# Moving stages of the second layer's FFN by one slot, and splitting the first load counter, in a two-layer gated cross-attention kernel

### What is the reference?

```python
x = x + tanh(g_xattn[0]) * attention(layernorm(x), ctx)          # 16 heads of 16, softmax over 375 keys
x = x + tanh(g_ffn[0])   * moe_top2(layernorm(x))                # 8 experts, 256 -> 1024 -> 256, relu
x = x + tanh(g_xattn[1]) * attention_top32(layernorm(x), ctx)    # softmax over the 32 highest scores of each row
# layer 1 FFN: sigmoid routing to 4 of 16 experts of 64 hidden units each
p = sigmoid(layernorm(x) @ expert_sel.T); top 4, divided by their sum
h = relu(layernorm(x) @ keys)                                    # 112 x (16*64)
x = x + tanh(g_ffn[1]) * ((h * p) @ values) * route_scale
```

### What was edited?

Layer 1: XN goes from slot 10 to 11, KEYS0 and SEL from 11 to 12, KEYS1 from 12 to 13, HWT0 from slot 0 to 1, HWT1 from 1 to 2, VAL from 2 to 3, K0 from 12 to 11; the last batch gets one more slot for VAL. Layer 0: the preparation of the first batch takes K0 before LN2Q. The key weights and their bias get a semaphore of their own and are loaded first, with the first rows between them; TensorE and ScalarE wait for these two alone at the beginning, and all engines that need the other first loads wait for them at layer 0's slot 9 of the preparation. One empty event before the expert work of the second group is dropped (REST_R).

```diff
 PLAN = (
...
-    {0: ("Q1", "HWT0"), 1: ("HWT1", "K1"), 2: ("XB", "VAL"), 7: ("O", "V01"), 8: ("LN1F", "V2"), 9: ("LN2F",),
-     10: ("XN", "LN1Q"), 11: ("KEYS0", "SEL", "LN2Q"), 12: ("KEYS1", "K0", "XQ"), 13: ("PICK", "Q0", "BO", "BOX")},
+    {0: ("Q1",), 1: ("HWT0", "K1"), 2: ("HWT1","XB"), 3: ("VAL",), 7: ("O", "V01"), 8: ("LN1F", "V2"), 9: ("LN2F",),
+     10: ("LN1Q",), 11: ("XN", "K0", "LN2Q"), 12: ("KEYS0", "SEL", "XQ"), 13: ("KEYS1", "PICK", "Q0", "BO", "BOX")},
 )
-PREP_SLOTS = ((4, 5, 8, 9, 10, 12, 13), (10, 11, 12, 13))
+PREP_SLOTS = ((4, 12, 5, 8, 9, 10, 13), (10, 11, 12, 13))
-REST_B, REST_R = 1, (11, 1, 1)
+REST_B, REST_R = 1, (11, 0, 1)
...
+    def settles(self):
+        return self.at[0] == (-1, 9)
...
-        for slot in range(SLOTS if n == BATCH else (RANKED + 1, 3)[layer]):
+        for slot in range(SLOTS if n == BATCH else (RANKED + 1, 4)[layer]):
...
             sp.dma_start(ctxT[0][:], io["ctxT"][0]).then_inc(ctx_landed[0], 16)
-            for k in "kv":
-                load(0, w[0, k][:], io[f"w{k}0"])
-            load(0, bias[0, "k"][:], io["bk0"])
+            sp.dma_start(w[0, "k"][:], io["wk0"]).then_inc(wk_landed, 16)
             sp.dma_start(X[:, 0, :], io["x"][:, 0, :]).then_inc(x0_landed, 16)
-            for k in "qo":
+            sp.dma_start(bias[0, "k"][:], io["bk0"]).then_inc(wk_landed, 16)
+            for k in "qvo":
                 load(0, w[0, k][:], io[f"w{k}0"])
...
                 if step.begins(0):
+                    pe.wait_ge(wk_landed, 32)
+                if step.settles():
                     pe.wait_ge(w0_landed, 16 * N_FIRST)
...
-            act.wait_ge(w0_landed, 16 * N_FIRST)
-            act.activation(tgates[:], gates[:], ACT.Tanh).then_inc(gates_ready, 1)
+            act.wait_ge(wk_landed, 32)
...
+                if step.settles():
+                    act.wait_ge(w0_landed, 16 * N_FIRST)
+                    act.activation(tgates[:], gates[:], ACT.Tanh).then_inc(gates_ready, 1)
...
-            dve.wait_ge(w0_landed, 16 * N_FIRST)
-            fold_bq(0)
-            dve.wait_ge(gates_ready, 1)
-            dve.tensor_tensor(groute[:], tgates[:, 3:4], route[:], ALU.mult)
             dve.wait_ge(x0_landed, 16)
...
+                if step.settles():
+                    dve.wait_ge(w0_landed, 16 * N_FIRST)
+                    fold_bq(0)
+                    dve.wait_ge(gates_ready, 1)
+                    dve.tensor_tensor(groute[:], tgates[:, 3:4], route[:], ALU.mult)
...
-N_FIRST = 4 + 3 + 1 + 2 + 2 + 1
+N_FIRST = 3 + 2 + 1 + 2 + 2 + 1
```

More of the change, by code:

```diff
@@ L455, in build @@
         x0_landed = sem("x0_landed")
+        wk_landed = sem("wk_landed")
         xr_landed = sem("xr_landed")
```

### What did one profiled run look like?

How to read it: one execution, slowest core, us unless ns; L and a number is a source line. 1 busy time by engine, 2 the same in 40 slices (tenths; PEclk the granted TensorE clock), 3 DMA queues, 4 the chain that set the end, 5 groups by cost and what they waited for, 6 DMA issues and landing times.

```text
span 1745.4 us, 30954 instructions
## 1 busy us (share of the span) xinstructions
PE 1397.2 (80%) x9750; PEld 1025.4 (59%) x9750; DVE 1174.7 (67%) x3585; ACT 927.8 (53%) x3110; POOL 981.3 (56%) x1432
## 2 busy tenths in 40 slices
PE   5999859999797769998898876758999865667665
PEld 3666537888464547777676645436887643444443
DVE  2344421000346987588887779998778999999993
ACT  4787745444376646555545554434655544444441
POOL 4777763221665676554554676556545665555552
PEclk8999989999788879998898988878999877777788
DMA  6000035786100313463344100033674100000000
GB/s 220 10 19 19 31 129 182 260 271 227 44 10 10 112 41 121 134 214 114 129 132 139 33 17 12 4 117 110 217 238 147 54 23 3 10 12 4 10 4 6
DMA packets 56934, 156.62 MB, mean 90 GB/s; under 512 B 14946, under 2 KB 36052, under 8 KB 43604
## 3 DMA queue, kind: packets, MB, share of 16 engines
q1 hardware_dynamic: 53700, 147.30, 25.5%
q0 software_dynamic: 3072, 7.34, 1.4%
HBM read 140.20 MB, written 14.42 MB: 89 GB/s over the span
## 4 chain that ended last, share of the span: by engine, by line
PE 38%; DVE 29%; POOL 14%; issue 8%; ACT 5%; POOLq 4%; DVEq 2%; DMA 0%; ACTq 0%
DVE rest L1162 13%; PE mb L808 9%; PE mb L801 8%; DVE tops L1170 8%; POOL etile L1004 6%; PE sc L654 4%; PE tb L663 3%; POOL rden L1011 2%; POOLq L1012 2%; PE mb L715 2%; PE mb L709 2%; DVE tops L1149 2%; DVE tops L1150 1%; PE mb L677 1%; PE sc L808 1%
## 5 line engine op out<-in xcount | busy, mean ns | idle before, releaser
L1004 POOL TENSOR_TENSOR etile<-etile,rden 128x375 f32<-128x375 f32 x448 | 355.2, 814 | 56.8 <-issue 30.1
L1162 DVE MATCH_REPLACE8 rest<-tops,rest 128x375 f32<-128x375 f32 x672 | 353.0, 533 | 0.0
L1170 DVE MAX8 tops<-rest 128x8 f32<-128x375 f32 x672 | 332.9, 537 | 0.0
L1030 POOL TENSOR_TENSOR etile<-etile,rest 128x375 f32<-128x375 f32 x224 | 216.6, 989 | 196.5 <-DVE rest L1162 196.4
L663 PEld LDWEIGHTS tb<-ident,etile 128*125 128x125 f32 x1344 | 201.0, 208 | 163.2 <-issue 129.9
L663 PE MATMUL tb<-ident,etile 128*125 128x128 f32 x1344 | 263.4, 318 | 28.6 <-ACT pT L874 20.1
L874 ACT ACTIVATE pT<-tb 125x384 f32<-125x384 f32 x448 | 212.9, 497 | 71.2 <-PE tb L663 70.7
L1146 DVE TENSOR_REDUCE top<-sc 128x2 f32<-128x750 f32 x112 | 104.5, 935 | 186.7 <-PE sc L654 185.3
L654 PE MATMUL sc<-kT,qs 32*128 32x375 f32 x512 | 132.4, 596 | 82.6 <-ACT etile L847 34.4
L844 ACT ACTIVATE etile<-sc,negm 128x375 f32<-128x375 f32 x224 | 128.4, 590 | 93.2 <-POOL negm L999 92.7
L847 ACT ACTIVATE etile<-sc,negm 128x375 f32<-128x375 f32 x224 | 128.5, 574 | 92.2 <-POOL negm L999 91.0
(11 more groups left out here) (228 smaller groups left out, 2461.7 us busy)
## 6 DMA issues: line engine op xcount, KB each, us to landing
w<-in_w SPq DMA_DIRECT2D x100, 1024.0 KB, 5.1
ctxT<-in_ctxT SPq DMA_DIRECT2D x32, 375.0 KB, 3.0
b<-in_b SPq DMA_DIRECT2D x50, 128.0 KB, 4.3
xrow<-tile_rows SPq DMA_DIRECT2D x50, 128.0 KB, 4.4
tile_out<-yrow SPq DMA_DIRECT2D x50, 128.0 KB, 5.0
tile_rows<-w SPq DMA_DIRECT2D x3, 768.0 KB, 12.8
out_x<-out_row SPq DMA_DIRECT2D x16, 112.0 KB, 1.9
X<-in_x SPq DMA_DIRECT2D x1, 1680.0 KB, 10.3
```

Source lines behind the costliest of these rows:

```text
L1004: pool.tensor_tensor(e[:], e[:], rden[layer][:, s:s + 1].broadcast_to([P, KEYS]), ALU.mult)\
L1030: pool.tensor_tensor(e[:], e[:], rest[(g + i) % RESTS][:], ALU.subtract)
L1162: ins = dve.match_replace(z[:], top[:, 8 * r:8 * r + 8], z[:] if r else e[:], 0.0)
L1170: linked(dve.max(tops[:, s + i, 8 * r + 8:8 * r + 16], rest[(g + i) % RESTS][:]))
```

### How fast was the old version?

| | |
|---|---|
| median of 3 runs | 1738.11 us (1732.89 to 1742.95) |
| the profiled execution, its span | 1747.2 us, 1745.4 us |
| TensorE busy (matmul) | 1397.2 us, 80% |
| VectorE busy | 1174.7 us, 67% |
| ScalarE busy | 927.8 us, 53% |
| GpSimd busy | 981.3 us, 56% |
| granted TensorE clock, mean | 0.882 |
| chain that ended last, by engine | PE 38%, DVE 29%, POOL 14%, issue 8%, ACT 5% |

### Faster or slower?

The edit saved 1.6% of the run time.

After the change the kernel takes 1711.01 us (median of 4 runs, 1707.98 to 1718.29); before it took 1740.53 us (4 runs beside them, 1732.89 to 1744.91). The ratio is 0.984 with a 95% interval of 0.9804 to 0.9877: 29.5 us less, 1.6%. The profiled execution has a span of 1712.2 us at a mean granted TensorE clock of 0.893, against 1745.4 us at 0.882; so the two traces differ by 33.2 us, somewhat more than the medians.

A forecast was written before the change was run, and what follows sets the result against it. The prediction took load waits to bound the first 22 us, and VectorE's selection or TensorE's queue the layer 1 slots. Its terms, 5 + 7 - 1 = 11 us, took 1738 to 1727 us, range 1712 to 1741.

The forecast's parts named there:

- Direction, faster by over 0.5%: Whole kernel: faster by over 0.5% was given chance 0.53, within 0.5% 0.37, slower 0.10.
- The start, 5 us: First 22 us: norm, K and transposes no longer wait for all 13 counted loads; about 5 of 9.98 us go.
- Handed on whole: Layer 0 runs alone in this order until layer 1 begins, so the start's gain of about 5 us should last undiminished.
- The waits for the hidden row: Layer 1 slot 0: moving the transposes one slot later returns a fifth of TensorE's 34.3 us of waits, about 7 us.
- most of that wait: Layer 1: one slot later takes most of the 34.3 us wait for the routed hidden row off TensorE.
- Nothing can come back where VectorE paces: From 1500 to 1600 us VectorE is busy 97.00 us of 100, TensorE 68.58, so no time can be regained there.
- The charge of 1 us for the later Q: Layer 1 slot 13: the second key product now stands ahead of Q, whose copies scores await; costs 1 us.
- the strongest way to slower: Later Q delays first scores of 15 batches by 1 us each beyond freed waits, work shifting to fuller slots; about 1750 us.
- At the end the chain is the same: End of the kernel: the chain of the last batch stays as before; no term in the sum.

### Why the prediction missed the size

**The main cause.** The gain is from taking the first half of the transposes of the routed hidden row (HWT0) out of slot 0 of layer 1, where it stood in TensorE's queue between Q's second half and the expert unit. With HWT0, the second half (HWT1) and the product behind them (VAL) one slot later, and nothing else edited, the kernel took 1720.18 us against 1743.19 us, ratio 0.9856 (0.9821 to 0.9891); with all of layer 1's stages moved, 1720.75 against 1739.82 us. With HWT0 left in slot 0 and only HWT1 and VAL moved it took 1735.72 us, ratio 0.997 (0.9937 to 1.0002). That is 15.5 us above the kernel with all three moved, on the same chip, with ranges that do not overlap. The generator also starts one expert tile's up product two steps earlier in both, so that does not tell them apart. The time between VectorE's selections of slots 0 and 2, summed over 16 batches, followed: 171.5 us before, 168.6 with HWT0 left, 150.0 with the three moved, 148.8 with the whole change. Other traces with the old places have 165.3 us (new start alone) and 163.1 us (dropped event alone), still 13 us and more above every trace with HWT0 moved.

**Direction, faster by over 0.5%: right. Size, 1727 us (1712 to 1741): wrong**, the kernel took 1711.01 us. 11 us were forecast and 29.5 came.

**The start, 5 us: about right as a term.** The first scores came at 15.71 us in place of 21.64 us, for the reason given: K, norm and transposes were done when the last load landed. With the new start alone the median was 5.2 us lower (1734.63 against 1739.82 us), with an interval that just includes no change (0.9948 to 1.0006). On top of the other parts it gave 2.3 us (1713.33 to 1711.01 us), with ranges that overlap. "Handed on whole" held in the trace of the start alone, where VectorE's first maximum came 6.0 us sooner and the one at 194 us 6.3 us sooner. It did not hold in that of the whole change, where 5.4 us at the first became 2.7 us at the 21st, under a clock of 0.61 from 30 to 37 us. The trace of the start alone had a clock of 1.00 from 37 to 47 us where that of before had 0.66, so how much of its 6.3 us is the start's is open.

**The waits for the hidden row, a fifth of 34.3 us = 7 us: this is the step that failed, as a mis-sized term.** It was to be about 7 us and the moved stages gave 19 to 23. Three things in it were wrong. First, the sum of TensorE's waits for the hidden row was taken as the bound. With the three stages alone moved these waits fell by 12.0 us, to 22.3 us, and the kernel gained 23.0 us. The sum leaves out what HWT0 did to the unit behind it without any wait of its own: it passed it a shared bank that ScalarE was still copying Q from, 2.94 us in batch 2, booked under another name (waits for the Q copies); such waits of the stages other than scores fell from 7.3 to 2.5 us over all batches, and stayed at 7.4 us with HWT0 left in slot 0. Second, no term was kept for the clock: behind the idle stretch in batch 2 the unit's 16 matmuls took 5.35 us at a clock of 0.72 before, and 3.63 us at 1.00 with HWT0 gone from slot 0. How much of this is the place's doing is open, since with HWT0 left in slot 0 and HWT1 and VAL moved, and with the new start alone too, TensorE had the same wait of 2.94 us there and the unit took 3.72 us at 1.00; between the trace with HWT0 left and the one with all three moved, both at 1.00, the place is worth 3.2 us in this batch (17.6 to 14.4 us). Over the whole stretch beside the second group's experts the clock was 0.93 before and 0.96 with the three stages moved, and the stretch fell from 326.8 to 310.8 us. A run with the new start alone had 0.97 there and 317.0 us with the old stages; with that as the base the place itself gave some 6 us, and the other 10 stand beside a clock that varies from run to run as well. That split is argued from single traces, not shown. The Trainium skill, "TensorE: Matmul & The Clock Gate", section "What's actually happening", says that the array's default state is the throttled one and activity releases it. The trace of before fits that, with 1.00 ahead of the idle stretch and 0.72 behind it; the two other traces with the same wait, at 1.00 on both sides, show that a wait of this length did not always lower the clock. Third, "most of that wait" did not go: half stayed with the whole change, 17.9 us in 6 waits.

**"Nothing can come back where VectorE paces": wrong, though small.** The busy share of 97% hid a wait at one place in each batch. VectorE waited 0.67 us for the scores of slot 2 in batch 15, since HWT1 and a group of transposes stood ahead of them; with them moved behind, the wait was gone. With the moved stages alone the stretch of layer 1 alone fell from 283.3 to 279.6 us, and to 279.8 us both with the three late ones moved and with HWT0 left in slot 0. With the whole change it fell only to 282.4 us, against 285.5 us with the event alone. The gaps from slot 0 to 2 of batches 10 to 14 fell from 45.6 to 38.8 us, but not by the order alone: with the dropped event and the old places they were 40.9 us.

**Left out: the empty event dropped ahead of the second group's expert work.** The prediction priced it at nothing. It lets the experts of that group end two steps earlier, inside layer 1's slots, and shortens the pause of layer 1 from 24.9 to 14.4 us. Alone it gave nothing at the end by the medians (1740.48 against 1739.82 us, ratio 1.0001, 0.998 to 1.0022), with 2.5, 2.2 and 3.4 us of it given back in later stretches of its trace. On top of the moved stages it gave 7.4 us (1720.75 to 1713.33 us), the second part of the miss. The clock stands in this comparison: its ten runs alone had 0.879 to 0.883, and at 0.881 they were about 5 us faster than before (1737.67 to 1742.31 against 1742.99 to 1747.87 us), while behind the moved stages its runs had the higher clock, 0.890 to 0.897 against 0.884 to 0.890. So whether it pays only behind the moved stages is open; in the traces the stretch beside the third group's experts fell by 6.9 us only with both (192.9 to 186.0 us, against 191.9 us with the event alone).

**The charge of 1 us for the later Q, and the strongest way to slower: small at most, and not told apart.** The gaps from slot 12 to slot 0 sum to 3.8 us more after than before (184.9 against 181.1 us), but with the event alone and Q in its old place they sum to 185.6 us. The scores' waits for the Q copies did not grow: 31.7 us before, 4.3 us after, or 36.1 and 22.6 us with the idle time before the same scores that the profile puts down to nothing. As moving the norm, the key products and K0 too left the kernel at 1720.75 us, against 1720.18 us with the three late stages alone (on another chip), neither that relief nor the charge shows at the end.

**"At the end the chain is the same": the last stretch took 67.0 us in place of 64.9.** The trace with the dropped event alone, which has the old stages, has 68.3 us there, so it isn't the moved stages; all traces with 67 to 69 us have a clock of 0.72 or 0.73, those with 65 us 0.79.

### What carries over to other kernels?

In an in-order queue the cost of a badly placed stage is not its own wait: look at what stands behind it, in time and in the rotation of shared buffers, where one stage more or less decides which buffer the next must wait for. Before writing off a stage because one engine is 97% busy, look for the short wait that recurs at the same slot of each batch. And measure gaps between marks that both kernels pass, slot by slot: 22.7 of 33.2 us stood in one of seven slot pairs, which no list of waits showed. Do it with more than one trace of the old kernel's order, as that one sum alone ranged over 8 us. And when a wait vanishes from such a list, see whether the same idle time has come back under another name: 13.9 us had.

### What did the runs show that was not expected?

- Times differ from run to run together with the granted clock, by more than most of the terms here. The kernel before ranged from 1731.27 us (clock 0.890) to 1747.87 us (0.881) over 19 runs of the same instructions, and the new start alone from 1726.56 (0.892) to 1744.44 us (0.879). Three or four runs and a trace each are not enough for a term of 5 us.
- The same order of instructions with the same idle stretch of 2.94 us was followed by a clock of 0.72 in one trace and of 1.00 in two others; the 16 matmuls behind it took 5.35 us and 3.72 us.
- Medians at different clocks can hide a term: the dropped event gave 0 by the medians before the stages moved and 7.4 us behind them, but about 5 us at the same clock already before.
